# An audio block with two state-space scans and eight experts on eight cores: expert gating by 8-value sorts, and a new order of work

## The chip, the cores and the metric

One Trainium2 chip runs the kernel on all 8 cores, each with 4 of the 32 clips. No core talks to another. The time is device time in microseconds of the slowest core. A run's time and the profile's span differ a little: the span runs from the first to the last instruction of one core.

## What is computed

The input has 32 clips of 750 frames of 64 channels. The reference, cut to what matters:

```python
h = prelu(clip_norm(depthwise_conv(x, taps=5, stride=2)))      # 375 tokens of 64 channels
# two mamba blocks, forward and backward, on layernorm(h)
x, z = split(u @ in_w.T); x = silu(conv4(x)); dt, B, C = split(x @ xproj_w.T)
delta = softplus(dt @ dt_w.T + dt_b)                            # 128 channels, 16 states each
state = exp(delta * A) * state + delta * x * B;  y = sum(state * C)
h = h + ((y + x * D) * silu(z)) @ out_w.T * 0.5                 # both directions added
# experts, on layernorm(h)
logits = xf @ gate_w + gate_b                                   # 8 experts
probs = softmax(logits); top2_vals, top2_idx = top_k(probs, 2)  # the other six weigh nothing
out = h + sum_e weight_e * (gelu(xf @ W1_e + b1_e) @ W2_e + b2_e)
```

Every expert is computed for every token; the gating makes the eight weights of a token, six of them zero. Of equal values top_k takes the first.

## The kernel before

A core has 4 clips (number c) and 8 units (number n = 2c + r, r the direction). The recurrence of a unit is cut into 4 steps of 32 channels by 16 states, so there are 32 steps. A step works on 128 partitions (32 channels by 4 states) and four blocks of 375 tokens, in two halves of 750 columns.

What VectorE does in a step (`scan`): two drives, du replicated by PE in ps_du times B in bcrep, written to ps_b; then two scans of ps_b with the decays in dec, written to states. After each of these four operations comes a place, point 0 to 3, where other work is put: the function `between` takes the entries of `BESIDE['dve'][(step, point)]`. POOL multiplies each step's states with C (`weight_states`). ScalarE makes the decays four steps ahead (`decays`, 4 exponentials each), and PE replicates the next step's du (`replicate_du`) ahead of its list of the step. There are six buffers for states, so the scan of step s waits for the state sum of unit (s-6)//4.

All else is a job: an entry such as ('x', n) or ('hid', c, e). PE computes a job into one of three banks of ps_job, in turn; another engine takes the result, which frees the bank for the third job after it. The kinds:

- cen, var, un: first layernorm. x, z: projections with SiLU. dt: softplus, gives delta. bc: B and C. brep, spread: B and delta of unit 0, replicated by PE. du: delta times x.
- sum: skip product and 16 matmuls over the states of a unit. gate: times silu(z), gives yz. out, add: the block's output. ecen, evar, eun: second layernorm.
- logit, gating, exps, trans: the expert weights of a clip. hid: hidden layer of one expert with GELU. exp: two experts' outputs. prod: times the weights. gather, base, result: their sum and the clip's output. spr: weights spread by PE for clip 3; clips 0 to 2 write them to memory and read them back as spread_w.

Each engine runs strictly in the order of its tables: `BEFORE` ahead of step 0, `BESIDE` behind each step, `DMAS` for the queue of SP. `('late',)` marks where PE's banks grow from 3 to 7, the four new ones being ps_b and ps_du, free once the scans are over. ScalarE needs a table load whenever its function's table changes (`table`): one for exp and ln, one for SiLU, one for GELU, and two loads for softplus.

The gating of a clip is a chain of 17 small operations (`gating_op`, i from 0 to 16) on 125 partitions by 3 x 8 values: the maximum by a reduction, comparison, the first of equal ones by a rank, the same for the second, then the sum of exponentials, its reciprocal and the product. Each waits for the one before it. For clips 0 and 1 they are put one by one at 17 points; clips 2 and 3 are done in one go behind the last step.

## Time and profile before

| | us |
|---|---|
| three runs | 257.72, 257.74, 256.52 (median 257.72) |
| the profiled execution's own time | 258.61 |
| its span on core 0, the longest | 256.8 |
| spans of the eight cores | 251.6 to 256.8 |
| busy on core 0: PE | 203.2 (79%) |
| VectorE | 201.4 (78%) |
| ScalarE | 177.3 (69%) |
| POOL | 120.4 (47%) |

No engine is busy all the time, and the shares are means over stages: before the first step at 37.8 us, the 32 steps up to 216.4 us, and the tail. Busy time and waits are to be read stage by stage, and an idle engine costs something only where another waits for it.

### The profile page before, as it was taken

What the parts mean: (1) busy time and instruction counts of PE and PEld (TensorE: products, weight loads), DVE (VectorE), ACT (ScalarE), POOL (GpSimd) and SP (SyncE); (2) the same over time, 40 slices, a digit from 0 to 9 for tenths busy, and PEclk for the clock granted to TensorE, in tenths of its full rate; (3) what the DMA queues carried; (4) which work ended last, traced back from release to release, by engine and by line L of the source; (5) the groups of instructions that cost most, each with busy time, mean ns of one, the idle gap of its engine ahead of it and who ended that gap; (6) DMA issues with size and microseconds to landing.
All of it is one profiled execution on the core that took longest, in us unless ns stands there. A gap on an engine that the chain in (4) does not pass through costs nothing.

```text
span 256.8 us, 2814 instructions; the slowest of 8 cores (251.6 to 256.8 us)
## 1 busy us (share of the span) xinstructions
PE 203.2 (79%) x810; PEld 97.0 (38%) x810; DVE 201.4 (78%) x274; ACT 177.3 (69%) x295; POOL 120.4 (47%) x52
## 2 busy tenths in 40 slices
PE   0968897566964998985799686729879789999995
PEld 0943333222322434321344331412323444365744
DVE  0862259998889998999969998999899999507232
ACT  2227769998996897998752799993665373387731
POOL 0300000599646776578556576677555596300000
PEclk9977988866885788886578868685889999999798
DMA  6910045936196565292679139408900320060000
GB/s 134 251 57 0 0 126 126 208 73 161 56 201 134 120 119 127 52 210 62 143 171 205 25 81 204 117 2 165 188 6 4 74 47 4 2 142 8 10 7 15
DMA packets 19003, 24.63 MB, mean 96 GB/s; under 512 B 2560, under 2 KB 18348, under 8 KB 18988
## 3 DMA queue, kind: packets, MB, share of 16 engines
q1 hardware_dynamic: 18700, 24.29, 44.2%
q10 hardware_dynamic: 288, 0.16, 0.3%
q8 instruction: 7, 0.11, 0.2%
q14 instruction: 8, 0.07, 0.1%
HBM read 22.30 MB, written 2.15 MB: 95 GB/s over the span
## 4 chain that ended last, share of the span: by engine, by line
PE 37%; ACT 20%; DVE 17%; issue 12%; DMA 10%; POOL 1%; SPq 1%; DVEq 0%; ACTq 0%; POOLq 0%
PE ps_job L514 26%; DVE states L1015 10%; PE ps_du L514 9%; ACT dec L822 8%; ACT L694 5%; DMA drep<-delta_scratch 4%; DVE ps_b L1001 3%; DMA spread_w<-bc_scratch 3%; PE ps_b L514 3%; DMA x_or_prod<-in_x 2%; DVE h L850 2%; ACT L700 2%; POOL states L1076 1%; DMA delta_scratch<-delta 1%; ACT delta L700 1%
## 5 line engine op out<-in xcount | busy, mean ns | idle before, releaser
L1076 POOL TENSOR_TENSOR states<-states,bcrep 128x1500 f32<-128x1500 f32 (+1 forms) x32 | 106.0, 3318 | 87.0 <-DVE states L1015 85.1
L1015 DVE TENSOR_TENSOR_SCAN states<-dec,ps_b 128x750 f32<-128x750 f32 x64 | 107.1, 1701 | 0.0
L822 ACT ACTIVATE dec<-drep,decay 128x374 f32<-128x374 f32 x112 | 57.9, 594 | 9.0 <-DVE states L1015 6.7
L1001 DVE TENSOR_TENSOR ps_b<-ps_du,bcrep 128x750 f32<-128x750 f32 x64 | 57.9, 933 | 4.7 <-PE ps_du L514 4.6
L694 ACT ACT_TABLE_LOAD x36 | 46.2, 1283 | 1.3 <-PEq L1099 0.7
L514 PE MATMUL ps_du<-du,w_sel_d 128*128 128x375 f32 x64 | 34.0, 629 | 5.8 <-DVE ps_b L1001 3.1
L514 PE MATMUL ps_job<-states,w_sum_n 128*32 128x375 f32 x224 | 24.4, 588 | 5.0 <-POOL states L1076 5.0
L514 PE MATMUL ps_job<-eun,w_w 128*128 128x375 f32 x50 | 22.5, 559 | 1.5 <-DVE x_or_prod L914 1.5
L514 PEld LDWEIGHTS ps_du<-du,w_sel_d 128*128 128x128 f32 x64 | 14.0, 240 | 22.7 <-issue 18.7
L700 ACT ACTIVATE hidden<-ps_job,w_cols 128x375 f32<-128x375 f32 x25 | 13.9, 575 | 12.0 <-PE ps_job L514 11.7
L514 PE MATMUL ps_job<-xs,w_wbc 128*32 128x375 f32 x48 | 11.8, 580 | 6.6 <-issue 5.0
L514 PE MATMUL ps_job<-un,w_conv_rep 128*128 128x375 f32 x32 | 13.6, 572 | 2.3 <-ACT delta L700 1.5
L514 PEld LDWEIGHTS ps_job<-states,w_sum_n 128*32 128x32 f32 x224 | 7.5, 126 | 20.4 <-issue 13.9
L514 PEld LDWEIGHTS ps_job<-eun,w_w 128*128 128x128 f32 x50 | 9.6, 211 | 11.0 <-issue 5.3
L514 PE MATMUL ps_job<-h,w_twin 128*64 128x377 f32 (+1 forms) x22 | 8.7, 751 | 6.2 <-ACT bc L700 2.2
L514 PE MATMUL ps_job<-un,w_wz 128*128 128x375 f32 x16 | 8.4, 626 | 6.3 <-issue 5.7
L514 PE MATMUL ps_b<-w_average 128*128 128x128 f32 x34 | 7.3, 395 | 6.6 <-DMA w_average<-in_average 6.6
L514 PE MATMUL ps_job<-sq,w_average 128*128 128x377 f32 (+1 forms) x14 | 8.3, 700 | 3.3 <-ACT cen L700 3.3
L850 DVE SCALAR_TENSOR_TENSOR h<-x_or_prod,w_cols,h 128x375 f32<-128x375 f32 x8 | 5.6, 696 | 6.1 <-ACT h L715 5.9
L514 PE MATMUL ps_job<-hidden,w_w 128*64 128x375 f32 x48 | 10.3, 524 | 0.0
L514 PEld LDWEIGHTS ps_job<-un,w_conv_rep 128*128 128x128 f32 x32 | 6.9, 223 | 8.9 <-issue 5.5
L1059 POOL TENSOR_TENSOR x_or_prod<-x_or_prod 128x750 f32<-128x750 f32 (+1 forms) x4 | 5.0, 1246 | 10.1 <-DVE x_or_prod L914 10.0
(146 smaller groups left out, 246.2 us busy)
## 6 DMA issues: line engine op xcount, KB each, us to landing
bcrep<-bc_scratch SPq DMA_DIRECT2D x28, 375.0 KB, 7.7
drep<-delta_scratch SPq DMA_DIRECT2D x28, 187.5 KB, 4.1
spread_w<-bc_scratch SPq DMA_DIRECT2D x6, 375.0 KB, 6.3
delta_scratch<-delta SPq DMA_DIRECT2D x7, 187.5 KB, 2.0
x_or_prod<-in_x SPq DMA_DIRECT2D x2, 375.0 KB, 5.6
bcrep<-bc_scratch SPq DMA_DIRECT2D x4, 187.5 KB, 3.9
w_w<-in_w SPq DMA_DIRECT2D x1, 512.0 KB, 5.5
bc_scratch<-bc SPq DMA_DIRECT2D x8, 46.9 KB, 2.7
```

Of the source, the lines that this page charges most:

```text
L514: return pe.matmul(*args, skip_group_check=True, **kw)
L694: act.preload_act_table_set(name)
L700: act.activation(to, bank(job)[0:rows, 0:columns], func, **kw).then_inc(taken(job), 1)
L822: ins = act.activation(dec[:, step % DEC_SLOTS, k * T + 1:k * T + T], drep[:, n % 2, g, seg(r)], ACT.Exp, scale=decay[:, 1, at:at + 1])
L850: v.scalar_tensor_tensor(h[:, n], x[:, n, parity, at:at + T], col("tok_w", tap), h[:, n], ALU.mult, ALU.add).then_inc(tap_added[n], 1)
L1001: v.tensor_tensor(ps_b[:, part].rearrange("p (a b) -> p a b", b=T), ps_du[:, step % 2, 0:T].unsqueeze(1).to_broadcast([P, NG // 2, T]), bc ...
L1015: v.tensor_tensor_scan(states[:, step % ST_SLOTS].rearrange(flat)[:, part][:, order], dec[:, step % DEC_SLOTS, r + i * half:r + i * half + ...
L1059: g.tensor_tensor(prod[:, 0:half], prod[:, 0:half], prod[:, half:2 * half], ALU.add).then_inc(gathered, 1)
L1076: g.tensor_tensor(states[:, step % ST_SLOTS, part], states[:, step % ST_SLOTS, part], bcrep[:, n % 2, 1, part], ALU.mult)\
```

## The change

The gating has 13 operations (i from 0 to 12). Three 8-value sorts (`max`, one for each block of tokens) give a token's logits in descending order; the first is subtracted; the first two are copied to two_best, whose other six values match nothing; three replacements (`match_replace`) put a very low value in place of the first match of each, so equal logits are told apart by position. One comparison with that value then selects the two. The rank table, its load and its copy are gone. An operation waits only where `GATING_NEEDS` says so, and `GATING_POINT` puts several at one point: seven half steps a clip. Clip 2's first nine are now put into steps 30 and 31 (place 4 x step + point: 123 to 126).

All order tables are new ones. The diff shows only a line or two of them:

```diff
-DMAS = [('load', 'w1'), ('write delta', 1), ('read delta', 1), ('write bc', 0), ('write bc', 1), ('read bc', 0),
...
+DMAS = [('write bc', 0), ('write delta', 1), ('load', 'w2'), ('read bc', 0), ('read delta', 1), ('write bc', 1),
...
-GATING_AT = {0: (72, 87), 1: (91, 106)}
-GATING_OPS = 16
-GATING_EARLY = 13
+GATING_AT = {0: (73, 81), 1: (96, 101), 2: (123, 148)}
+GATING_OPS = 12
+GATING_EARLY = 9
+GATING_NEEDS = {4: 3, 5: 3, 6: 5, 10: 9, 11: 8, 12: 11}
+GATING_POINT = (0, 1, 1, 1, 2, 2, 3, 3, 3, 0, 1, 1, 2)
...
-                    act.wait_ge(gating, GATING_OPS * n + 2)
-                    act.activation(probs[:], logits[:], ACT.Exp).then_inc(exps_ready, 1)
+                    act.wait_ge(gating, GATING_OPS * n + 4)
+                    act.activation(probs[:], probs[:], ACT.Exp).then_inc(exps_ready, 1)
...
-                elif i > 1:
-                    v.wait_ge(gating, GATING_OPS * c + i - 1)
+                elif i in GATING_NEEDS:
+                    v.wait_ge(gating, GATING_OPS * c + GATING_NEEDS[i])
...
-                if i in (1, 4, 7, 10):
-                    ins = v.tensor_reduce(of_token, {1: logits, 4: candidate, 7: second_choice, 10: candidate}[i][:], AX.X, ALU.max)
-                elif i == 2:
-                    ins = v.tensor_tensor(logits[:], logits[:], wide, ALU.subtract)
-                elif i == 3:
-                    ins = v.scalar_tensor_tensor(candidate[:], logits[:], 0.0, rank, ALU.is_equal, ALU.mult)
-                elif i in (5, 11):
-                    ins = v.tensor_tensor(first_choice if i == 5 else second_choice[:], candidate[:], wide, ALU.is_equal)
-                elif i == 6:
-                    ins = v.scalar_tensor_tensor(second_choice[:], first_choice, -BELOW_ALL, logits[:], ALU.mult, ALU.add)
-                elif i == 8:
-                    ins = v.tensor_tensor(candidate[:], second_choice[:], wide, ALU.is_equal)
+                if i in (1, 2, 3):
+                    ins = v.max(ordered[:, i - 1], logits[:, i - 1])
+                elif i == 4:
+                    ins = v.tensor_tensor(probs[:], logits[:], ordered[:, :, 0:1].to_broadcast([CT, CHUNKS, EXPERTS]), ALU.subtract)
+                elif i == 5:
+                    ins = v.tensor_copy(two_best[:, :, 0:2], ordered[:, :, 0:2])
+                elif i in (6, 7, 8):
+                    ins = v.match_replace(candidate[:, i - 6], two_best[:, i - 6], logits[:, i - 6], -BELOW_ALL)
                 elif i == 9:
-                    ins = v.tensor_tensor(candidate[:], candidate[:], rank, ALU.mult)
-                elif i == 12:
-                    ins = v.tensor_tensor(first_choice, first_choice, second_choice[:], ALU.add)
-                elif i == 13:
                     ins = v.tensor_reduce(of_token, probs[:], AX.X, ALU.add)
-                elif i == 14:
+                elif i == 10:
                     ins = v.reciprocal(of_token, of_token)
-                elif i == 15:
-                    ins = v.tensor_tensor(probs[:], probs[:], wide, ALU.mult)
+                elif i == 11:
+                    ins = v.scalar_tensor_tensor(probs[:], candidate[:], -BELOW_ALL, probs[:], ALU.is_equal, ALU.mult)
                 else:
...
-                    ins = v.tensor_tensor(weight[:], probs[:], first_choice, ALU.mult)
+                    ins = v.tensor_tensor(weight[:], probs[:], wide, ALU.mult)
...
-                        if place == (first + i if i < GATING_EARLY else then + i - GATING_EARLY):
+                        if place == (first + GATING_POINT[i] if i < GATING_EARLY else then + GATING_POINT[i]):
```


Three places of the order follow. The rows name the line, operation and tiles; a "x2" is two such in a row. First PE in steps 2 to 4. The ps_du rows are the replicated du; the wdt row is a dt job, conv_rep x, w_wz z, w_twin cen, w_wbc bc. Before:

```order
L514 MATMUL ps_du<-du,w_sel_d 128x375
L514 MATMUL ps_job<-un,w_wz 128x375 x2
L514 MATMUL ps_job<-h,w_twin 64x377 x2
L514 MATMUL ps_du<-du,w_sel_d 128x375
L514 MATMUL ps_job<-un,w_wz 128x375
L514 MATMUL ps_job<-xs,wdt 128x375
L514 MATMUL ps_job<-h,w_twin 64x377 x2
```

And now:

```order
L508 MATMUL ps_du<-du,w_sel_d 128x375
L508 MATMUL ps_job<-xs,wdt 128x375
L508 MATMUL ps_job<-un,w_conv_rep 128x375 x2
L508 MATMUL ps_job<-h,w_twin 64x377 x2
L508 MATMUL ps_job<-un,w_wz 128x375
L508 MATMUL ps_du<-du,w_sel_d 128x375
L508 MATMUL ps_job<-xs,w_wbc 32x375
L508 MATMUL ps_job<-xs,wdt 128x375
```

The cen job of clip 2 stood behind two z jobs and ahead of du 5 (the second ps_du row here before); it has moved to step 0, and cen of clip 3 and one z now stand ahead of du 5.

Second, ScalarE in steps 10 to 12; dec is a step's four exponentials, delta the softplus of a dt job, xs and sz the SiLU of x and z. Before:

```order
L700 ACTIVATE bc<-ps_job 32x375 x2
L822 ACTIVATE dec<-drep,decay 128x374 x4
L694 ACT_TABLE_LOAD
L700 ACT_TABLE_LOAD
L700 ACTIVATE delta<-ps_job,w_cols 128x375
L694 ACT_TABLE_LOAD
L822 ACTIVATE dec<-drep,decay 128x374 x4
L700 ACTIVATE bc<-ps_job 32x375
L822 ACTIVATE dec<-drep,decay 128x374 x8
```

And now:

```order
L762 ACTIVATE h<-ps_job 64x375
L816 ACTIVATE dec<-drep,decay 128x374 x4
L688 ACT_TABLE_LOAD
L694 ACT_TABLE_LOAD
L694 ACTIVATE delta<-ps_job,w_cols 128x375 x2
L688 ACT_TABLE_LOAD
L694 ACTIVATE xs<-ps_job,w_cols 128x375
L694 ACTIVATE sz<-ps_job 128x375
L688 ACT_TABLE_LOAD
L694 ACT_TABLE_LOAD
L694 ACTIVATE delta<-ps_job,w_cols 128x375
L694 ACTIVATE bc<-ps_job 32x375 x2
```

Where one softplus stood between decays, there are now three in two pairs of loads, with a SiLU load between, in one step, and the two bc behind them.

Third, PE around the end of the scans; eun,w_w is a hid job, hidden,w_w an exp job, states,w_sum_n the state sum, w_ident,weight the trans job. Before:

```order
L514 MATMUL ps_job<-hidden,w_w 64x375 x2
L514 MATMUL ps_job<-w_gate_w,eun 125x8 x3
L514 MATMUL ps_job<-hidden,w_w 64x375 x2
L514 MATMUL ps_b<-eun,w_w 128x375 x2
L514 MATMUL ps_du<-xs,skip 128x375
L514 MATMUL ps_du<-states,w_sum_n 32x375 x16
L514 MATMUL ps_du<-w_ident,weight 8x125 x3
L514 MATMUL ps_job<-eun,w_w 128x375
```

And now:

```order
L508 MATMUL ps_job<-hidden,w_w 64x375 x4
L508 MATMUL ps_job<-eun,w_w 128x375 x2
L508 MATMUL ps_job<-hidden,w_w 64x375 x2
L508 MATMUL ps_job<-eun,w_w 128x375
L508 MATMUL ps_job<-xs,skip 128x375
L508 MATMUL ps_job<-states,w_sum_n 32x375 x16
L508 MATMUL ps_job<-w_ident,weight 8x125 x3
L508 MATMUL ps_job<-h,w_ident 64x375
L508 MATMUL ps_job<-yz,w_wo 64x375 x2
```

The state sum of the last unit has moved from ps_du to a bank of ps_job, and the two hid jobs on ps_b that stood ahead of it are gone from there; the logits of clip 2 stand further ahead.

## Rows read from the trace of the kernel before

**Rows 1.** The cores: span and mean granted TensorE clock.

```profile
core 0: 256.8 us, clock 0.814
...
core 4: 251.6 us, clock 0.875
```

**Rows 2.** Busy time by engine, steps and tail; count, clock, DMA share, GB/s.

```profile
37.80:216.40 178.60, 139.38 (x520) 59.09 (x519) 169.64 (x182) 138.03 (x230) 114.97 (x42) 0.77 0.54 112
216.40:256.80 40.40, 37.23 (x176) 21.90 (x176) 15.69 (x51) 21.61 (x35) 2.75 (x3) 0.94 0.13 30
```

**Rows 3.** Timeline of VectorE, first drives, step 3, last scans: start, us, what.

```profile
37.82 1.79 DVE L1001 TENSOR_TENSOR ps_b<-ps_du,bcrep 128x750 f32<-128x750 f32 x2 [1.22 <-PE ps_du L514]
...
52.63 1.76 DVE L1001 TENSOR_TENSOR ps_b<-ps_du,bcrep 128x750 f32<-128x750 f32 x2
54.31 3.31 DVE L1015 TENSOR_TENSOR_SCAN states<-dec,ps_b 128x750 f32<-128x750 f32 x2
57.54 1.76 DVE L1001 TENSOR_TENSOR ps_b<-ps_du,bcrep 128x750 f32<-128x750 f32 x2
...
213.04 3.31 DVE L1015 TENSOR_TENSOR_SCAN states<-dec,ps_b 128x750 f32<-128x750 f32 x2
```

**Rows 4.** Waits of VectorE from 37.8 to 216.4: total, times, longest.

```profile
DVE ps_b L1001 <- PE ps_du L514: 4.6, 4, 1.2
DVE yz L1026 <- PE ps_job L514: 4.3, 3, 1.8
DVE x_or_prod L914 <- DMA spread_w<-bc_scratch: 1.1, 1, 1.1
```

**Rows 5.** Timeline of VectorE, operations that waited.

```profile
63.77 1.79 DVE L1001 TENSOR_TENSOR ps_b<-ps_du,bcrep 128x750 f32<-128x750 f32 x2 [1.25 <-PE ps_du L514]
...
71.36 0.55 DVE L1026 TENSOR_TENSOR yz<-ps_job,sz 128x375 f32<-128x375 f32 x1 [1.73 <-PE ps_job L514]
...
129.13 1.79 DVE L1001 TENSOR_TENSOR ps_b<-ps_du,bcrep 128x750 f32<-128x750 f32 x2 [0.84 <-PE ps_du L514]
...
133.15 0.55 DVE L1026 TENSOR_TENSOR yz<-ps_job,sz 128x375 f32<-128x375 f32 x1 [1.78 <-PE ps_job L514]
...
182.39 0.61 DVE L914 SCALAR_TENSOR_TENSOR x_or_prod<-ps_job,w_cols,spread_w 128x375 f32<-128x375 f32 x1 [1.06 <-DMA spread_w<-bc_scratch]
```

**Rows 6.** Timeline of VectorE, gating in a step and in the tail.

```profile
163.42 1.71 DVE L1015 TENSOR_TENSOR_SCAN states<-dec,ps_b 128x750 f32<-128x750 f32 x1
165.05 0.16 DVE L944 TENSOR_TENSOR logits<-ps_job,w_gate_b 125x24 f32<-125x24 f32 x1
165.12 0.94 DVE L1001 TENSOR_TENSOR ps_b<-ps_du,bcrep 128x750 f32<-128x750 f32 x1
...
195.87 3.31 DVE L1015 TENSOR_TENSOR_SCAN states<-dec,ps_b 128x750 f32<-128x750 f32 x2
...
217.58 0.19 DVE L950 TENSOR_REDUCE ps_b<-logits 125x3 f32<-125x24 f32 x1
217.80 0.18 DVE L952 TENSOR_TENSOR logits<-logits,ps_b 125x24 f32<-125x24 f32 x1
```

**Rows 7.** Timeline of VectorE, a prod and what follows.

```profile
191.56 0.58 DVE L914 SCALAR_TENSOR_TENSOR x_or_prod<-ps_job,w_cols,spread_w 128x375 f32<-128x375 f32 x1
192.06 1.70 DVE L1015 TENSOR_TENSOR_SCAN states<-dec,ps_b 128x750 f32<-128x750 f32 x1
```

**Rows 8.** Timelines of PE and ScalarE ahead of step 5.

```profile
60.66 1.53 PE L514 MATMUL ps_job<-h,w_twin 128*64 128x377 f32 x4 [2.21 <-ACT bc L700]
62.12 1.62 PE L514 MATMUL ps_du<-du,w_sel_d 128*128 128x375 f32 x2
...
60.15 0.46 ACT L700 ACTIVATE bc<-ps_job 32x375 f32<-32x375 f32 x1
```

**Rows 9.** Timeline of PE, a state sum (skip and states), and one at the low clock.

```profile
88.98 0.94 PE L514 MATMUL ps_job<-xs,skip 128*128 128x375 f32 x2
89.85 3.29 PE L514 MATMUL ps_job<-states,w_sum_n 128*32 128x375 f32 x32
...
173.95 5.23 PE L514 MATMUL ps_job<-states,w_sum_n 128*32 128x375 f32 x32 [5.01 <-POOL states L1076]
```

**Rows 10.** ScalarE: timeline, then the groups of table loads.

```profile
84.72 1.28 ACT L694 ACT_TABLE_LOAD   x1
86.02 0.48 ACT L700 ACTIVATE sz<-ps_job 128x375 f32<-128x375 f32 x1
...
89.82 4.09 ACT L822 ACTIVATE dec<-drep,decay 128x374 f32<-128x374 f32 x8
...
96.51 0.57 ACT L700 ACTIVATE delta<-ps_job,w_cols 128x375 f32<-128x375 f32 x1
...
L694 ACT ACT_TABLE_LOAD x36 | 46.2, 1283 | 1.3 <-PEq L1099 0.7
...
L700 ACT ACT_TABLE_LOAD x6 | 7.7, 1283 | 0.0
```

**Rows 11.** Timeline of PE from the end of the scans.

```profile
216.40 1.53 PE L514 MATMUL ps_b<-eun,w_w 128*128 128x375 f32 x4 [0.37 <-DVE states L1015]
217.77 0.79 PE L514 MATMUL ps_du<-xs,skip 128*128 128x375 f32 x2
...
251.45 2.28 PE L514 MATMUL ps_job<-w_fold,x_or_prod 128*125 128x64 f32 x12
```

**Rows 12.** Timeline of POOL, the last half state.

```profile
214.88 1.78 POOL L1076 TENSOR_TENSOR states<-states,bcrep 128x750 f32<-128x750 f32 x1 [0.79 <-DVE states L1015]
```

## What I expect

> **What bounds the kernel now.** I read the cores first: core 0 is the longest with 256.8 us at a granted clock of 0.814, core 4 the shortest with 251.6 at 0.875 [rows 1]. I then cut the span where the scans end. From the first drive at 37.8 to the last scan's end at 216.4 us [rows 3] the vector engine is busy 169.6 of 178.6 us and PE only 139.4; from 216.4 to the end PE is busy 37.2 of 40.4 us and the vector engine 15.7 [rows 2]. So there are two stages with two bounds: the 32 scan steps belong to VectorE, the tail behind them to PE.
>
> A scan step with nothing beside it is two drives and two scans and repeats every 4.91 us (52.63 to 57.54) [rows 3]; 32 of them are 157.1 us. The stage is 178.5 us long, so 21.4 us stand between the steps. The waits view names 10.0 us of them: 4.6 for the replicated du of PE, 4.3 for state sums of PE before a gate, 1.1 for the spread weights' DMA [rows 4]. The other 11.4 us are small operations in between. The timeline shows where the waits sit: 1.25 us before step 5, 1.73 before gate 0, 0.84 before step 17, 1.78 before gate 3, 1.06 before the first prod [rows 5].
>
> The case rests on these 10 us, for the gating itself is cheap inside the steps. From a scan to the next big operation it takes 1.70 us with a 24-element operation between (163.42, 165.05, 165.12), against 1.62 without (half of the pair of 3.31, less the overlap): about 0.08 us each [rows 6]. In the tail, where nothing lies between two dependent ones, one takes 0.22 us (217.58 to 217.80) [rows 6].
>
> **The change, part by part.**
>
> *The operations.* Before, clips 0 and 1 have 34 gating operations inside the steps: 34 x 0.08 = 2.7 us. After, clips 0 and 1 have 26 and clip 2 has nine: 35, or 2.8 us at the same price. The 8-value sort and the first-match replacement have no row. The nearest are the 24-element operations: below I take 0.08 us as now, above the dependent 0.22 us, and twice that if a replacement is two instructions. These 18 (nine sorts, nine replacements in the steps) then cost 1.4 us or up to 9 x 0.22 + 9 x 0.44 = 5.9 us, 4.5 us more. I take 0.08, because they stand in independent threes and their dependent partners are a half step away, as now. One more prod moves into the steps, 0.50 us (191.56 to 192.06) [rows 7]. The content of the steps grows by 0.1 + 0.5, say +0.7 us.
> The Trainium skill ("Vector Engine (DVE) Microarchitecture Reference", section 3.9) makes a load of the needles the prerequisite of each replacement, a further instruction; nine more at the row's price would put 0.7 us on the sum. No trace here shows it yet.
>
> *Before the first step.* The new order puts x2 behind both softplus, so SiLU's table comes back (1.28 us), and brep2 needs x2's bank. The softplus pair starts 0.6 us sooner as x2 is out of its way. By the rows of that stretch the first drive comes at 38.1 instead of 37.8: +0.3.
>
> *Waits in the steps.* PE is in order, and the du of the next step stands behind all jobs of the lists before it; each job needs its bank, which ScalarE empties in its own order. Step 5 waits today because cen2 is ahead of du5 and its bank is freed by bc3 on ScalarE, at 60.6 (PE starts cen2 at 60.66, du5 at 62.12) [rows 8]. In the new order cen2 is in step 0 and the last job ahead of du5 is z0, whose bank (dt2's) is empty at about 58.0: ScalarE ends decays(7) at 54.9, two loads 2.57, softplus 0.57. du5 is then ready at 60, step 5 wants it at 62.7: that 1.25 goes. Gate 0 moves three half steps later, behind the sum it waits for: 1.73 goes. In the same way I walked every step's du, sum and gate, with 0.94 a job, 4.2 a state sum at this clock [rows 9], 2.05 four decays and 1.28 a load [rows 10]. Gates 2 and 3 move to (14,2) and (17,3), half steps after their sums end; weights of clip 0 are written some 14 us before the first prod. All of the 10.0 us have their cause removed. New waits: 0.2 us at step 6 (its scan needs sum 0), and one large.
>
> The large one: the scan of step 14 waits for sum 2, whose bank comes free with bc4. From the start of step 11 ScalarE is, by my walk, 2.0 us behind; then decays(15) 2.05, softplus loads 2.57, dt7 and dt5 1.07, SiLU load 1.28, x6 and z2 0.95, loads 2.57, dt6 0.57, bc4 0.36: 13.4 us. Sum 2 adds 4.2: 17.6, while the scan wants it at 3 x 4.91 + 1.70 = 16.4. A wait of 1.2 to 1.5 us. Total new waits 1.9. Three more places have under 0.5 us to spare (du10, du30, eun2 in step 30). PE's jobs take longer at the low clock: a state sum 5.23 us instead of 3.29 [rows 9]. I therefore give back 2.0 us there. Waits: -10.0 + 1.9 + 2.0 = -6.1 us.
>
> *ScalarE's loads.* The order has 47 table loads for 42, 5 x 1.28 = 6.4 us [rows 10], and ScalarE is idle for 40 of the 178.6 us [rows 2], so only the chain above feels them. The row prices a switch at 1.30 us: load at 84.72, next activation at 86.02 [rows 10].
> The Trainium skill ("ScalarE: Activation LUTs", section "What ACT_TABLE_LOAD costs") puts about 2.66 us on a switch, drain included; the five would then be 13.3 us. The trace disagrees and decides.
>
> *DMA.* On SP read bc 0 now stands ahead of read delta 1 and the experts' two weights move into the steps. decays(4), the first reader of delta 1, is wanted by the scan of step 4 at 59.5 and ScalarE reaches it at 43.6, as today. Nothing from this.
>
> *The tail.* Today the scans end at 216.35; PE does two hidden jobs on the freed banks and starts sum 7 at 217.77, and its last matmul ends at 253.73, with hardly a gap [rows 11]: 37.4 us after the scans. The new order has hid(2,3) and hid(2,2) and more in steps 30 and 31, so that behind sum 7 the same jobs are left as now (three hidden jobs of clip 2, all of clip 3), but sum 7 comes first. It is held by hid(2,6) (ScalarE's exponential stands in the way until gating operation 4, then a GELU load) and by POOL's 1.78 us on the last half state [rows 12]: sum 7 starts about 0.4 us before the scans end, not 1.4 after them. 1.8 earlier, less 0.3 to 0.8 us of gaps in clip 3's chain (ScalarE has three hidden before evar3, logit3 comes fourth): -1.0. Clip 3's gating falls from 17 dependent operations (3.7 us at 0.22) to about 2.1; base2 and the other hidden jobs cover it on PE, so nothing is counted.
>
> Sum: +0.7 + 0.3 - 6.1 - 1.0 = -6.1 us against the profiled execution's own 258.61 (span 256.8 and 1.8 around it): 252.5. The three runs have a median of 257.72, 0.9 below it, so 251.6 us.
>
> **Rivals.**
> *The waits only move (half come back).* Low clock after each pause and the three thin places: a job at half clock is 0.5 us longer, six in a chain 3 us. Then -3: 254.7. For it: PE pauses of several us today, followed by slow jobs, as at 173.95 behind 5.01 us [rows 9]. Against: the places that wait now have 2 us and more to spare.
> *Nothing changes.* If the steps keep as many waits as now, the content's +1.0 and the tail's -1.0 cancel: 257.7. For it: the order before has 10 us of waits too.
> *Sorts and replacements are dear.* +4.5 us: 256.1. Against: no 24-element operation shows such a price.
> *Slower: ScalarE falls behind at steps 11 to 14.* There every microsecond is a microsecond of the scan, through bc4 and sum 2. It decides from about 6 us more than the 1.3 worked out; two loads and POOL's du5, which waits for dt5 ahead of the weighting of step 11, would have to come later together with them. At 9 us more: 260.5.
> The Trainium skill's figure for a switch ("ScalarE: Activation LUTs", as above) would put about 6.9 us on that chain's five loads; the row at 84.72 speaks against it.
>
> **How the numbers follow.** My sum (249 to 254): 0.50. Less slip than I allow, 247 to 249: 0.08. Half back or dear sorts (254 to 256.4): 0.20. No change: 0.12. ScalarE behind: 0.10. About 0.5% is what can be told from no change here, that is 256.4 to 259.0. Faster 0.78, same 0.12, slower 0.10. Range 248 to 257.2: it leaves out the slower case and the lowest edge.
>
> **What would show it.** Right: waits of the vector engine between first drive and last scan of 3 to 5 us, no wait at step 5 or gate 0; a wait of 1 to 2 us before the scan of step 14 for sum 2; last scan's end near 210.5; sum 7 ahead of every ps_b job; 37 us or less from there to PE's end. Wrong: waits at du10, du30 or eun2 of more than 2 us each; starts beyond a sort or replacement more than 0.15 us apart; ScalarE at dt7 more than 5 us after the start of step 11.

## The result: 0.8% slower in the timed comparison

The changed kernel takes 258.27 us (median of 13 runs, 257.04 to 259.13), the kernel before 256.52 on the same chip (13 runs, 255.38 to 257.74): ratio 1.008, 95% interval 1.0057 to 1.0102. Forecast were 251.6 us and a range from 248.0 to 257.2. The profiled execution took 258.62 us, level with the 258.61 of the one before, on which my sum stood; that one turned out 2.1 us above the median of its kernel. In some executions of every kernel the cores of one die run longer at a lower clock; these are left out of all ratios and means, and where a trace was of such a kind only its other die is read.

The cores of the changed kernel, span and granted clock:

```profile
core 0: 250.7 us, clock 0.897
...
core 2: 256.8 us, clock 0.867
...
core 6: 249.1 us, clock 0.912
```

The longest core, 2, has the span of before's longest [rows 1], and the shortest is 2.5 us shorter than before's. The forecast (a span of 250.7 or so) stands on cores 0 and 6, but a program ends with its slowest core. Steps and tail on core 2:

```profile
38.37:217.27 178.90, 133.56 (x530) 57.15 (x531) 170.17 (x191) 146.90 (x239) 115.37 (x42) 0.85 0.55 114
217.27:256.80 39.53, 36.36 (x171) 21.61 (x170) 11.53 (x36) 17.11 (x31) 2.49 (x2) 0.91 0.15 30
```

The 32 steps take 178.9 us as against 178.6 [rows 2], the tail 39.5 as against 40.4. So the steps did not become shorter on the longest core. The waits of VectorE in them, core 2:

```profile
DVE states L998 <- PE ps_job L508: 4.2, 2, 2.3
DVE ps_b L949 <- ACT probs L783: 2.0, 1, 2.0
DVE x_or_prod L905 <- PE ps_job L508: 1.4, 2, 1.2
DVE ps_b L984 <- PE ps_du L508: 1.2, 2, 0.8
DVE ps_b L984 <- DMA bcrep<-bc_scratch: 0.3, 1, 0.3
```

And core 6:

```profile
DVE x_or_prod L905 <- PE ps_job L508: 1.4, 2, 0.8
DVE states L998 <- PE ps_job L508: 0.9, 2, 0.7
DVE ps_b L984 <- PE ps_du L508: 0.3, 1, 0.3
```

All waits of [rows 4] went, as forecast: none before step 5, none before gate 0 or 3. In their place core 2 has 9.1 us of others. The view counts the wait that ends with the first drive (0.5 us here, 1.22 before [rows 3]), which lies ahead of the steps: inside them it is 8.6 us for 8.8 before. Core 6 has 2.6. Over all eight cores the mean is 5.9 us (6.9 in a second execution), for 7.8 before. The largest are scans that wait for a state sum, whose states buffer they overwrite (sum 0 before the scan of step 6, sum 2 before that of step 14):

```profile
71.57 1.72 DVE L998 TENSOR_TENSOR_SCAN states<-dec,ps_b 128x750 f32<-128x750 f32 x1 [1.97 <-PE ps_job L508]
...
115.89 1.72 DVE L998 TENSOR_TENSOR_SCAN states<-dec,ps_b 128x750 f32<-128x750 f32 x1 [2.27 <-PE ps_job L508]
```

Why is sum 0 late? PE on core 2, from its last job ahead of a pause to that sum (the row behind the skip):

```profile
55.35 0.85 PE L508 MATMUL ps_job<-h,w_twin 128*64 128x377 f32 x4
59.52 1.62 PE L508 MATMUL ps_job<-un,w_wz 128*128 128x375 f32 x2 [3.32 <-ACT delta L694]
60.93 1.46 PE L508 MATMUL ps_du<-du,w_sel_d 128*128 128x375 f32 x2
62.32 1.46 PE L508 MATMUL ps_job<-xs,w_wbc 128*32 128x375 f32 x2
63.71 1.62 PE L508 MATMUL ps_job<-xs,wdt 128*128 128x375 f32 x2
...
68.71 2.74 PE L508 MATMUL ps_job<-states,w_sum_n 128*32 128x375 f32 x32
```

z 0 waits 3.3 us for the bank of dt 2, and then each job takes 1.46 to 1.62 us where the same jobs take 0.79 to 0.90 at the full clock: that is the lower of the two levels, 1.2 GHz. Behind the pause of step 11 the granted clock of core 2 is 0.63 (104 to 112 us), ahead of sum 2. On core 6 the pause is as long, but z 0 and du 5 behind it are at the full clock, and only the jobs after them at the lower one:

```profile
57.19 0.90 PE L508 MATMUL ps_job<-un,w_wz 128*128 128x375 f32 x2 [3.54 <-ACT delta L694]
57.92 1.00 PE L508 MATMUL ps_du<-du,w_sel_d 128*128 128x375 f32 x2
59.12 1.43 PE L508 MATMUL ps_job<-xs,w_wbc 128*32 128x375 f32 x2 [0.19 <-ACT xs L694]
...
65.48 2.73 PE L508 MATMUL ps_job<-states,w_sum_n 128*32 128x375 f32 x32
```

Its sum starts 3.2 us sooner. Of these, 1.4 are the earlier start of its steps (36.94 us as against 38.37), 0.9 are there by the start of z 0, and 0.9 come behind it. The stretch from 56 to 68 us, cores 2 and 6 (the granted clock is the third number from the end):

```profile
56.00:68.00 12.00, 8.68 (x19) 3.74 (x18) 12.00 (x11) 10.17 (x14) 8.97 (x6) 0.72 0.49 118
...
56.00:68.00 12.00, 10.51 (x50) 4.21 (x50) 12.00 (x11) 11.01 (x17) 9.65 (x5) 0.86 0.73 157
```

It is 0.72 on cores 2, 3 and 7 and 0.86 on the other five, and these three are the cores with the longest spans (256.8, 255.4, 256.3). The clock of this stretch doesn't decide it alone: in a second profiled execution ("changed again" below) it is 0.72 on five cores with spans from 250.8 to 256.9, and 0.86 on three with 248.9 to 254.9.

The wait of 2.00 us at step 25 has another cause, on ScalarE: its first exponentials on delta 7 wait for their transfer, and the gating exponential stands behind them:

```profile
172.97 4.11 ACT L816 ACTIVATE dec<-drep,decay 128x374 f32<-128x374 f32 x8 [4.01 <-DMA drep<-delta_scratch]
176.99 0.21 ACT L783 ACTIVATE probs<-probs 125x24 f32<-125x24 f32 x1
```

One more new wait is small on core 2 (0.3 us) and large on others: the first drive of step 16 needs B of unit 4 (bcrep). Core 1:

```profile
123.64 0.95 DVE L984 TENSOR_TENSOR ps_b<-ps_du,bcrep 128x750 f32<-128x750 f32 x1 [2.51 <-DMA bcrep<-bc_scratch]
```

Six of the eight cores have it, with 0.3 to 2.5 us, and none has it in the kernel before. In the second execution the four longest cores have 1.6 to 2.6 us of it. Two things changed for it: ScalarE takes bc 4 at 106 to 112 us where it did at 104 to 108 before, and the queue reads it back behind the writes of delta 5 and delta 6 instead of straight behind its own write. No run here parts the two.

The gating itself, clip 0, core 2: three sorts, and three replacements of two instructions each (one pair shown):

```profile
139.01 0.28 DVE L941 MAX8 ordered<-logits 125x8 f32<-125x8 f32 x3
139.20 1.70 DVE L998 TENSOR_TENSOR_SCAN states<-dec,ps_b 128x750 f32<-128x750 f32 x1
...
141.81 0.08 DVE L947 MATCH_VALUE_LOAD candidate<-two_best,logits 125x8 f32 x1
141.88 0.15 DVE L947 MATCH_REPLACE8 candidate<-two_best,logits 125x8 f32<-125x8 f32 x1
...
142.22 0.94 DVE L984 TENSOR_TENSOR ps_b<-ps_du,bcrep 128x750 f32<-128x750 f32 x1
```

0.19 us for three sorts (0.06 each), 0.41 for three replacements (0.14 each): not dear.

### The profile page after: what moved, and what is told of

Read it like the earlier page. It is cut to its first block, busy times and chain, and to the rows that moved or that the text cites. A ratio compares the mean times of both kernels' runs of the same rounds, so it can differ in the third digit from the quotient of the medians.

```text
span 256.8 us, 2810 instructions; the slowest of 8 cores (249.1 to 256.8 us)
## 1 busy us (share of the span) xinstructions
PE 195.0 (76%) x810; PEld 93.1 (36%) x810; DVE 197.7 (77%) x270; ACT 183.2 (71%) x300; POOL 120.2 (47%) x52
## 4 chain that ended last, share of the span: by engine, by line
PE 29%; ACT 25%; DMA 16%; DVE 14%; issue 12%; SPq 3%; ACTq 0%; DVEq 0%
PE ps_job L508 19%; ACT dec L816 11%; DMA drep<-delta_scratch 6%; ACT L688 6%; DVE states L998 6%; PE ps_du L508 5%; PE ps_b L508 4%; DMA bcrep<-bc_scratch 3%; DVE ps_b L984 3%; DMA x_or_prod<-in_x 2%; DVE h L844 2%; ACT L694 2%; DMA bc_scratch<-weight_t 2%; SPq L449 1%; DMA delta_scratch<-delta 1%
## 5 line engine op out<-in xcount | busy, mean ns | idle before, releaser
L508 PE MATMUL ps_du<-du,w_sel_d 128*128 128x375 f32 x64 | 30.0, 562 | 16.6 <-DVE ps_b L984 16.6
L508 PE MATMUL ps_job<-eun,w_w 128*128 128x375 f32 x50 | 21.6, 541 | 4.6 <-issue 1.3
L508 PEld LDWEIGHTS ps_du<-du,w_sel_d 128*128 128x128 f32 x64 | 12.6, 214 | 28.9 <-issue 25.2
L508 PE MATMUL ps_job<-states,w_sum_n 128*32 128x375 f32 x256 | 23.0, 499 | 0.0
L508 PE MATMUL ps_job<-hidden,w_w 128*64 128x375 f32 x52 | 12.4, 557 | 1.0 <-DVE yz L1009 1.0
L508 PE MATMUL ps_job<-xs,w_wbc 128*32 128x375 f32 x48 | 10.5, 513 | 2.1 <-ACT delta L694 1.2
L508 PE MATMUL ps_b<-w_average 128*128 128x128 f32 x34 | 6.4, 352 | 7.5 <-DMA w_average<-in_average 7.5
L789 ACT ACTIVATE weight_t<-ps_job 8x375 f32<-8x375 f32 x4 | 2.8, 712 | 12.2 <-PE ps_job L508 12.2
L508 PE MATMUL ps_job<-xs,wdt 128*128 128x375 f32 x16 | 8.8, 648 | 3.1 <-ACT bc L694 1.6
L905 DVE SCALAR_TENSOR_TENSOR x_or_prod<-ps_job,w_cols,spread_w 128x375 f32<-128x375 f32 x13 | 7.7, 602 | 3.3 <-PE ps_b L508 1.8
```

The source lines that it names most:

```text
L508: return pe.matmul(*args, skip_group_check=True, **kw)
L789: act.activation(weight_t[rows].rearrange("q (p c) -> q c p", c=CHUNKS), bank(entry)[rows, 0:T].rearrange("q (c p) -> q c p", c=CHUNKS), A ...
L905: v.scalar_tensor_tensor(prod[:, pair], bank(job)[:, 0:T], col("b2", pair), spread_w[:, pair], ALU.add, ALU.mult).then_inc(taken(job), 1)
```

## The experiments

**Measure.** Each kernel was compared with the kernel before on its own chip, in groups of four or two. "Mean core" is the mean span of the eight cores over its executions, "slowest" the mean of the longest core of each. In the last column stands before's mean core in the same group: it moves from chip to chip with its granted clock (0.868: 252.6; 0.848: 253.1; 0.840: 254.4; 0.831: 254.9 us).

| kernel | ratio to before, 95% | mean core | slowest | before |
|---|---|---|---|---|
| changed (first chip) | 1.008 [1.0057, 1.0102] | 253.3 | 256.6 | - |
| changed again | 1.0015 [0.9946, 1.0084] | 253.2 | 256.4 | 253.1 |
| before again | 1.001 [0.9985, 1.0035] | 255.1 | 257.9 | 254.9 |
| operations only | 1.0112 [1.0068, 1.0156] | 257.6 | 260.6 | 254.9 |
| ... sorted values in PSUM | 1.0134 [0.9988, 1.028] | 255.1 | 259.1 | 253.1 |
| ... shifted | 1.0048 [0.9993, 1.0103] | 253.4 | 256.5 | 252.6 |
| seven buffers | 0.9967 [0.9932, 1.0002] | 253.5 | 256.6 | 254.9 |
| two fillings | 0.9817 [0.9765, 0.987] | 250.3 | 252.8 | 254.9 |
| step 3 filled alone | 0.9924 [0.9876, 0.9972] | 251.1 | 253.9 | 252.6 |
| fillings elsewhere | 0.9923 [0.989, 0.9956] | 253.1 | 255.6 | 254.4 |
| two fillings, delta 7 first | 0.9875 [0.9809, 0.9941] | 250.2 | 252.6 | 252.6 |
| before, three fillings | 0.9986 [0.9923, 1.0049] | 251.8 | 255.7 | 252.6 |
| all | 0.989 [0.979, 0.999] | 249.8 | 252.8 | 253.1 |
| all, once more | 0.9818 [0.9783, 0.9852] | 250.1 | 252.6 | 254.4 |
| all, seven buffers | 0.9892 [0.9791, 0.9994] | 249.9 | 252.9 | 253.1 |

**Before and after, unchanged.**

> The kernel before, unchanged, for the spread over its cores and for what a comparison of a kernel with itself gives. Every theory expects 1.000 within 0.3%. For the cores: if the loss of the change is one of the slowest of eight cores only, the mean over the cores of the kernel before is above that of the changed kernel (253.3 in its profiled execution) and only the slowest is level: mean about 255, slowest about 256 (the profiled execution of before: mean 255.0, slowest 256.8, so 1.8 apart; the changed kernel: 253.3 and 256.8, so 3.5 apart). If the changed kernel is slower on every core, the mean of before is near 252.

> The changed kernel, unchanged, on the chip of the next three: a reference for them, and to see how far its standing to the kernel before depends on the chip. Theory (the change shortens the mean core by 1.5 to 2 us and the slowest one hardly, because PE's low clock falls now on one core, now on another, and makes sum 0 or sum 2 late there): slowest core within 1% of before, 0.997 to 1.010; mean of the eight cores 253 to 253.5. Rival (slower on every core): mean over the cores above that of before.

A comparison of the kernel with itself gives 1.001. The changed kernel's mean core is 253.3 and 253.2 us on two chips, while before's ranges over 2.3 us. On the second chip the two kernels are level (1.0015). My theory of a shorter mean core isn't borne out there (253.2 and 253.1), nor is the rival's longer one. The interval (0.9946 to 1.0084) holds both 1 and the 1.008 of the first chip, so the loss of 0.8% is shown on the first chip and neither confirmed nor refuted on the second. In the kernel before, too, the slowest core lies 2.6 to 3.1 us above the mean; in the changed one 3.1 to 3.3. Where before's clock is low (0.83), the changed kernel was not run.

**Are the new operations dear?** The new gating code with the lists and the DMA order of the kernel before:

```diff
-GATING_AT = {0: (73, 81), 1: (96, 101), 2: (123, 148)}
+GATING_AT = {0: (72, 87), 1: (91, 106)}
```

> The new gating operations in the order of the kernel before (its lists for all engines, its DMA order, gating of clips 0 and 1 from steps 18 and 22; clip 2's gating stays in the tail). My theory: the new operations cost nothing that can be told: two clips x 13 operations, three of them in two instructions, by 0.08 is 2.6 us for 2.7 before; the tail's gating is covered by PE. 256 to 257.5, ratio 1.000 +- 0.004; VectorE waits in the steps stay at the 10 us of the kernel before, at steps 5 and gates 0 and 3. The loss then belongs to the order. Rival (the operations are dear, a replacement above all): 2 us or more slower, ratio 1.008 or above, which would be the whole loss of the change. Second rival: the operations alone gain through the tail (clip 2's and clip 3's gating shorter by 1.6 us each): 1 us faster, 0.996.

My theory fell: 1.1% slower, the rival's figure. VectorE and POOL of core 0 show where three operations of the new gating are long, and no sort or replacement is among them:

```profile
138.92 0.95 DVE L948 COPY two_best<-ordered 125x6 f32<-125x6 f32 x1
...
157.91 0.17 DVE L954 RECIPROCAL ps_b<-ps_b 125x3 f32<-125x3 f32 x1
157.99 2.60 DVE L956 SCALAR_TENSOR_TENSOR probs<-candidate,probs 125x24 f32<-125x24 f32 x1
...
167.11 1.66 DVE L946 TENSOR_TENSOR probs<-logits,ordered 125x24 f32<-125x24 f32 x1
```

```profile
138.79 1.05 POOL L1055 TENSOR_TENSOR du<-delta,xs 128x375 f32<-128x375 f32 x1
...
157.21 3.34 POOL L1063 TENSOR_TENSOR states<-states,bcrep 128x1500 f32<-128x1500 f32 x1 [1.01 <-DVE states L1001]
165.36 3.37 POOL L1063 TENSOR_TENSOR states<-states,bcrep 128x1500 f32<-128x1500 f32 x1 [4.80 <-DVE states L1001]
```

Each slow operation ends within 0.05 us of the POOL operation beside it: 139.87 and 139.84, 160.59 and 160.55, 168.77 and 168.73. All eight cores show three such, at the same places of the order (on cores 4 and 5 the first is the subtraction in place of the copy beside it). It is no wait in the waits view: VectorE counts as busy. The Trainium skill ("SBUF — State Buffer", section "Who interferes with whom") states that a VectorE instruction with two SBUF inputs contends with a GpSimd instruction that reads SBUF, that a copy in a two-port mode contends with GpSimd too, and that of two such the one issued second is blocked until the first is done. The trace agrees. The next two runs part operand from place.

Later by one, two and one half steps:

```diff
-GATING_AT = {0: (72, 87), 1: (91, 106)}
+GATING_AT = {0: (73, 89), 1: (92, 106)}
```

> The new operations in the old order as before (that run: 1.011), but clip 0's early part one half step later, its late part two, clip 1's early part one. Nothing else differs. Theory (three of the new operations, the subtraction with two SBUF inputs, the copy, and the masking with two SBUF inputs, wait while POOL multiplies states, 0.95, 2.60 and 1.66 us in that run for 0.16 where POOL is idle): all of them take 0.15 to 0.20 again, 4.4 us come back on every core, 257.5 to 259, ratio 0.993 to 1.000. Rival (the operations are slow whatever POOL does, or a late exponential held them): they keep 1 us or more, ratio 1.008 to 1.013.

Same place, sorted values in PSUM:

```diff
+        ordered = ps_b[0:CT, NG * T + CHUNKS:NG * T + CHUNKS + CHUNKS * EXPERTS]...
```

> The new operations in the old order as in the first such run (1.011, at the same places), with one thing changed: the sorted values stand in PSUM instead of SBUF, so that the subtraction has one SBUF input and the copy reads PSUM. The masking keeps its two SBUF inputs. Theory (an operation with two SBUF inputs, or a copy from SBUF to SBUF, cannot run beside a POOL operation and waits for its end): the subtraction of clip 1 falls from 1.66 us to 0.16 to 0.2, clip 0's copy or subtraction from 0.95 to 0.16, and the masking of clip 0 stays at 2.6. 2.3 us of 4.4 come back: ratio 1.000 to 1.005. Rival (the wait is for POOL's operation as such, by place and not by operand): all three stay, 1.008 to 1.013.

With the values in PSUM the subtraction and the copy are short beside POOL, and the masking, which keeps two SBUF inputs, is still held:

```profile
156.84 2.61 DVE L957 SCALAR_TENSOR_TENSOR probs<-candidate,probs 125x24 f32<-125x24 f32 x1
...
165.96 0.16 DVE L947 TENSOR_TENSOR probs<-logits,ps_b 125x24 f32<-125x24 f32 x1
166.05 0.15 DVE L949 COPY two_best<-ps_b 125x6 f32<-125x6 f32 x1
```

Shifted, all are short (159.94, 0.17 us, for the masking). Summed from 100 to 220 us, the three kinds take 5.8 us with the operations only, 3.8 with PSUM, 1.4 shifted, 1.5 in the changed kernel (means of the cores). The length of the 32 steps less VectorE's waits in them shows the same, as a mean of the eight cores, which differ by under 0.8 us within a kernel: 169.7 us before, 173.6 with the operations only, 171.3 with PSUM, 169.0 shifted, 170.2 in the changed kernel. So out of POOL's way the new gating is 0.7 us shorter than the old one, and in its way 3.9 longer. The mechanism is shown in these durations. The intervals of the ratios are too wide to show it: 1.0134 with PSUM, an interval 3% wide, and 1.0048 shifted, above my forecast of 0.993 to 1.000 but with 1 in its interval. The changed kernel's three kinds are short because its order puts them where POOL doesn't hold them: it hides a cost that its operations have.

**The state sums.** Seven buffers (with spread_w laid on un to make room):

```diff
-ST_SLOTS = 6
+ST_SLOTS = 7
```

> The changed kernel with seven state buffers in place of six (spread_w lies on un, which is no longer read by then, to make room). A scan then waits for a state sum one step later: sum 0 at step 7 instead of 6, sum 2 at step 15 instead of 14. My theory (late sums 0 and 2 on the cores with a low clock cost 4.2 us of the slowest core): both waits gone or under 0.3 us, 4 us off the slowest core at most, of which part goes to waits that come next (gates 0 and 2 stand behind the sums in the next steps): 254.5 to 256, ratio to before 0.992 to 0.998. Rival (the lateness only moves to the next reader, the gate or the next sum): waits of state scans gone, the same 4 us before yz or du, 257.5 to 258.5, ratio 1.005 to 1.008.

Mean core and slowest (253.5, 256.6) are those of the changed kernel; the ratio is lower because before is slower on this chip. The scans' wait is gone, and others stand in its place on core 2:

```profile
DVE ps_b L985 <- DMA bcrep<-bc_scratch: 4.2, 1, 4.2
DVE ps_b L985 <- PE ps_du L509: 2.6, 3, 1.9
```

The rival held: a buffer doesn't make a late chain sooner. The 4.2 us are the wait of step 16, which is longer here since the scan of step 14 no longer waits for sum 2 ahead of it; both hang on bc 4. The next kernel fills PE's pauses, with matmuls whose result nothing reads, on a ps_du bank that the step's drives have left:

```diff
-        3: [('dt', 2), ('x', 3), ('cen', 3), ('z', 0)],
+        3: [('dt', 2), ('x', 3), ('cen', 3), ('keep', 3, 12), ('z', 0)],
-        11: [('dt', 5), ('x', 6), ('z', 2)],
+        11: [('dt', 5), ('x', 6), ('keep', 11, 12), ('z', 2)],
+                if kind == "keep":
+                    pe.wait_ge(drive_ready, 2 * (n + 1))
+                    for _ in range(entry[2]):
+                        mm(ps_du[:, n % 2, 0:P], w["average"][:], w["average"][:], start=True, stop=True)
```

> The changed kernel with twelve matmuls of 128 columns, whose result nothing reads, in each of two pauses of PE: in step 3 ahead of z 0 (56.2 to 59.5 us in the profiled execution, after which seven jobs ran at half clock) and in step 11 ahead of z 2 (100.6 to 104.0, then four jobs at half clock). Theory that the low clock follows the pause: the jobs behind them run at 0.79 to 0.90 us in place of 1.46 to 1.62, sum 0 starts about 3 us sooner and sum 2 about 2, the scans of steps 6 and 14 wait under 0.5 us on every core, and the slowest core gains 3 to 4: 254 to 255.5, ratio 0.990 to 0.996. Rival (the low clock comes from somewhere else, or moves to a later stretch when PE works more): jobs behind the pauses still at 1.46 on the slowest core, 258 +- 0.7, ratio 1.003 to 1.010, or slower yet, as 2.6 us of matmuls at full clock become 5 at half.

1.8% faster than before on the chip where before is slowest; against the changed kernel on its two chips the mean core falls by 3.0 us and the slowest by 3.8. PE of core 2:

```profile
55.35 2.94 PE L508 MATMUL ps_du<-w_average 128*128 128x128 f32 x24
58.95 0.90 PE L508 MATMUL ps_job<-un,w_wz 128*128 128x375 f32 x2 [0.65 <-ACT delta L699]
59.69 0.79 PE L508 MATMUL ps_du<-du,w_sel_d 128*128 128x375 f32 x2
...
66.60 2.73 PE L508 MATMUL ps_job<-states,w_sum_n 128*32 128x375 f32 x32
```

The jobs behind the pause are at the full clock, on all eight cores (1.00 over 56 to 68 us). Sum 0 starts 2.1 us sooner, z 0 itself only 0.6, which is the earlier start of this core's steps (37.78); the other 1.5 are won behind the pause. VectorE waits 2.4 to 5.0 us in the steps, a mean of 4.0 for 5.9; my forecast had 3.9. The scans' waits for a sum are 0.5 to 1.1 us, not under 0.5 as I expected, and the wait of step 16 is 0.3 us as a mean of the cores, for 0.9 before the filling. Of core 2:

```profile
DVE states L1003 <- PE ps_job L508: 1.6, 2, 1.1
DVE x_or_prod L910 <- PE ps_job L508: 1.4, 2, 1.2
DVE ps_b L954 <- ACT probs L788: 1.3, 1, 1.3
```

Step 3's filling alone:

> The changed kernel with the twelve idle matmuls in step 3 alone (ahead of z 0, where PE paused 3.3 us); the pause of step 11 stays. Theory (each pause costs where its own state sum is late: sum 0 through the first, sum 2 through the second): of the 2.6% that both brought against the changed kernel, half or a little more stays: ratio to before 0.990 to 0.997; the wait before the scan of step 6 is under 0.7 us, that before step 14 or a du near it is 1.5 to 2.5 again on the cores at the low clock. Rival (one pause decides all, since what is late at step 6 is what is late later): 0.982 to 0.986.

The mean core has 2.2 of the 3.0 us. Three cores wait 1.6 to 2.2 us for one sum, and two others 2.3 and 2.5 for a du: the theory holds as far as means from different chips can tell, and the pause of step 3 is the dearer one. The same work two steps ahead of the pauses:

```diff
+        1: [('keep', 1, 12)],
+        9: [('keep', 9, 12)],
```

> The changed kernel with the same two packs of twelve idle matmuls, but in steps 1 and 9, two steps ahead of the pauses that stand before z 0 and z 2. Theory (what counts is that PE has work in the pause itself): the jobs behind the pause of step 3 run at 1.46 to 1.62 us again on most cores, sum 0 and sum 2 are late as in the changed kernel, mean of the cores 253 to 254, ratio level with the changed kernel on the same chip (1.0 to 1.008). Rival (more work on PE anywhere raises the clock): mean of the cores under 251.5, ratio under 0.99.

Mean core 253.1 us, as in the changed kernel. Over 56 to 68 us the clock is 0.64 to 0.73 on all eight cores, and core 0 shows the old picture:

```profile
57.99 1.62 PE L510 MATMUL ps_job<-un,w_wz 128*128 128x375 f32 x2 [4.31 <-ACT delta L701]
59.40 1.46 PE L510 MATMUL ps_du<-du,w_sel_d 128*128 128x375 f32 x2
```

So what counts is work in the pause, not the amount of work. (The pause itself is 4.1 to 4.3 us long in this run. Its slowest core is 0.9 us shorter than the changed kernel's on other chips, which I can't explain.) The Trainium skill ("TensorE: Matmul & The Clock Gate", section "HAM oscillation — how this bites in real kernels") has this as a pattern of its own: a wait that recurs makes the next compute start at half rate. The runs agree in the main; on core 6 of the changed kernel, behind 3.54 us, the first two jobs were at the full clock.

Is it a gift to any order? The kernel before, with eight, twelve and ten such matmuls in its pauses of steps 2, 3 and 6:

> The kernel before with idle matmuls in three of its own pauses of PE: eight in step 2 ahead of bc 3, twelve in step 3 ahead of cen 2, ten at the end of step 6. Theory (the old order's waits come from banks that ScalarE frees late, and from gates placed ahead of their sums, not from PE's clock): the wait for du at step 5 stays at 1.0 or more, gate 0 gains 1 us or less, in all 0.5 to 1.5 us faster, 0.994 to 0.998; the new order with such filling (0.982) is then the better of the two by over 1%. Rival (the filling gives the same to either order): 0.974 to 0.980, and the change would be worth nothing or a loss at either clock.

0.9986, mean core 0.8 us under before's on that chip, its slowest level. The rival (0.974 to 0.980) is out: three fillings give the old order 0.8 us where two give the new one 3.0. That the old order owes nothing else to the clock is not shown: other pauses of it are not filled, and its mean core rises as its granted clock falls from chip to chip.

**The transfer, and a best version.** The read of delta 7 ahead of clip 0's weights, beside the two fillings:

```diff
-DMAS = [..., ('write w', 0), ('read w', 0), ('read delta', 7), ...]
+DMAS = [..., ('read delta', 7), ('write w', 0), ('read w', 0), ...]
```

> The changed kernel with both fillings, and on the DMA queue the read of delta 7 ahead of clip 0's weights (write w 0, read w 0) instead of behind them. Theory: ScalarE's first exponential on delta 7 no longer waits for the transfer (4.0 us on the slowest core of the changed kernel), the exponential of clip 1's gating is on time and the 0.3 to 1.3 us that VectorE waited at step 25 are gone; the weights of clip 0 come 4 us later, which the first prod has to spare. 0.978 to 0.981, 0.5 us below the fillings alone (0.982). Rival: the 4 us were hidden by ScalarE's slack on most cores: no difference, 0.981 to 0.984.

The step 25 wait is gone on all four cores read, but the mean core is 250.2 for 250.3. The ratio, 0.9875, lies above both forecasts, as before is fastest on this chip; its interval is 1.3% wide. The rival (no difference) is the nearer one, and the time is not settled. A third filling in step 15 and two prods later, on top of it, and that with seven buffers:

```diff
+        15: [('keep', 15, 12)],
-        (31, 1): [('prod', 1, 3), ('prod', 1, 0)],
+        (31, 2): [('prod', 1, 3), ('prod', 1, 0)],
```

> The changed kernel with three fillings (steps 3, 11 and 15, the last ahead of z 6, where PE paused 4.5 us and sum 3 followed at the low clock), the read of delta 7 ahead of clip 0's weights, and the two prods of step 31 one half step later, where their matmuls are over. Theory: waits of VectorE in the steps 2 to 3.5 us on most cores, 1.2 less at the prods than with the two fillings: scans end at 209 to 212, 253 to 254, ratio 0.976 to 0.982. Rival (what remains is two late state sums and other short waits, and the third filling delays du 17): no better than the two fillings, 0.982 to 0.988.

> The kernel with three fillings, the earlier read of delta 7 and the later prods once more, because its first comparison rested on four fast runs of the kernel before and gave an interval two per cent wide. Theory: mean of the cores 249.5 to 250.5, about 3 us under the changed kernel; ratio 0.978 to 0.990. Rival: the interval reaches 1 again and nothing was gained over before that can be told.

> The same with seven state buffers. Theory: with PE's jobs at the full clock the scans' waits for sums 0 and 2 (0.7 to 1.6 us in all with the fillings) go too: 0.972 to 0.980. Rival (the wait moves to the reader that comes next, as in the run with seven buffers alone, where waits for bcrep of 1.2 to 4.2 us and for du came in place of 4 us): level with the run before, within 0.3%.

The prods' wait of 1.2 to 1.8 us went. In its place the gate of unit 7, behind the last scan, waits 1.2 to 1.7 us for its sum on all eight cores, for 0.6 with two fillings. And the subtraction of clip 2's gating now meets a POOL operation and ends with it: it takes 0.4 to 1.2 us on the cores of these versions and 0.17 on all eight with two fillings. The mean core is 0.2 to 0.5 us under that of two fillings. These versions beat the kernel before by 1.1 to 1.8%, by the chip, but nothing here tells them from the two fillings alone. Seven buffers add nothing: 0.9892, where I had forecast 0.972 to 0.980.

## Why the prediction was wrong

- **Which waits go.** Right: none of [rows 4] is left. But 1.22 of the 10.0 us end with the first drive [rows 3], ahead of the steps, so only 8.8 were there to win, and the small operations took 12.6 us and not 11.4.
- **New waits, 1.9 us, and 2.0 for the low clock.** Here it failed: of the -6.1 us of this term, -0.2 came on core 2, and -1.9 as a mean of the cores (7.8 to 5.9). I named the place at step 14 and the one at step 6, and priced the clock with a flat 2.0 us, "I therefore give back 2.0 us there". Core 2 waits 8.6 us in the steps instead of 3.9. Of these, 4.2 are for sums 0 and 2, for which I had 1.4 to 1.7: each stands at the end of a chain of jobs at the lower clock. 2.0 are for delta 7's transfer, 1.4 stand before the two last prods, where my walk had none, and 0.8 before step 13. I had walked with 0.94 us a job although [rows 9] show a sum of 5.23 us behind a pause of 5.01. With the pauses filled the mean of the waits is 4.0, my 3.9. The rival "the waits only move" named this mechanism and priced it at 3 us: that is what the fillings took off the mean core.
- **One core for eight.** I walked one core. Cores 0 and 6 met the forecast span of 250.7 (250.7 and 249.1), but the mean of the profiled executions fell only from 255.0 to 253.3. The distance of the slowest core from the mean is 3.3 us. But my sum started from before's slowest, which lies 1.8 above its mean in that execution and 2.6 to 3.1 over many, so at most 1.5 of the miss is this.
- **DMA, "Nothing from this".** Wrong: I followed delta 1's queue place and neither delta 7's, which moved behind clip 0's weights (2.0 us on core 2, 0 to 2.0 by core), nor the read of bc 4, which moved behind the writes of delta 5 and 6 (0.3 us on core 2, 0 to 2.5 by core).
- **Content, +0.7.** Measured +0.6 on core 2 (178.9 less 157.1 less 8.6 is 13.2, for 12.6) and +0.5 as a mean, so the term is right, but not for my reasons: a sort costs 0.06 us and not 0.08, a replacement 0.14. The Trainium skill ("Vector Engine (DVE) Microarchitecture Reference", section 3.9) names the load ahead of a replacement, and the trace agrees: two instructions each. By these prices and the prod it would be +0.9; what took 0.3 to 0.4 off is not known.
- **A price that I didn't look for.** I took 0.08 us "because they stand in independent threes". What decides is where POOL is: in the old places the three kinds take 4.3 us more (5.8 for 1.5). That the new order keeps them clear of it is luck, for nothing in the prediction looks at it.
- **The start, +0.3.** 38.37 on core 2 as against 37.82 on before's core 0: +0.55. As a mean of the cores it is +0.2 (36.9 to 39.0 by core, 35.8 to 39.0 before): right.
- **The tail, -1.0.** Right on core 2, -0.6 as a mean of the cores. Sum 7's skip starts at 216.49 and the scans end at 217.27; PE ends at 253.67, 36.4 us after them, for 37.4 before [rows 11]:

```profile
216.49 0.79 PE L508 MATMUL ps_job<-xs,skip 128*128 128x375 f32 x2
217.22 2.74 PE L508 MATMUL ps_job<-states,w_sum_n 128*32 128x375 f32 x32
...
251.30 2.37 PE L508 MATMUL ps_b<-w_fold,x_or_prod 128*125 128x64 f32 x12
```

On core 2, set against before's core 0, the terms are then +0.6, +0.55, -0.2 and -1.0: nothing, as measured. As means of the cores they are +0.5, +0.2, -1.9 and -0.6, -1.8 us in all, for -1.7 measured. That the timed comparison shows a loss of 0.8% and not a tie is the level: I took 0.9 off for the median of three runs, and 13 runs put it 2.1 below, while the changed kernel's median is 0.35 below its profiled execution.

What stays open: why before's clock and time change with the chip and the changed kernel's hardly do, and so how the two stand on other chips; why one core is at the lower clock behind a pause and another not; and what the late read of bc 4 costs by itself.

## What to carry to other kernels

Price a pause of PE by what comes behind it: a chain of jobs at the lower clock costs the stage that waits for its end, and filling two pauses with idle matmuls was worth 3 us of 253, where one more buffer was worth nothing. Walk every moved transfer, the last one too. Read the waits on all eight cores before one core is taken for them, and take out of a view's total what lies ahead of the stage. Before VectorE operations are changed or moved, look at their operands: an operation with two SBUF inputs, or a copy from SBUF to SBUF, beside a running POOL operation ended only with it.

## What was not expected of the hardware

A 24-element operation of VectorE took 0.16 us or 2.60, by whether POOL was at work and whether both inputs lay in SBUF; the profile shows it as busy. After pauses of 3.3 and 3.5 us PE was at the lower clock on one core and at the full one on another, in the same program and run. Idle matmuls in the pauses made one order of the same work 3 us shorter (mean core) and another 0.8.
